# Values products one period later, the last values ahead of batch 0's projection, and the residual of the last batch placed by VectorE

### Which function is being tuned?

```python
def _layernorm(x, axis=-1, eps=1e-05):
    m = jnp.mean(x, axis=axis, keepdims=True)
    v = jnp.var(x, axis=axis, keepdims=True)
    return (x - m) / jnp.sqrt(v + eps)

def _L0_xattn_ref(query_tokens, key_or_value_tokens, mask, Wq, bq, Wk, bk, Wv, bv, Wo, bo):
    b, s, d = query_tokens.shape
    h, dh = (16, 16)
    def proj(x, W, bias):
        y = jnp.einsum('bsd,ed->bse', x, W) + bias
        return y.reshape(b, -1, h, dh).transpose(0, 2, 1, 3)
    q = proj(query_tokens, Wq, bq)
    k = proj(key_or_value_tokens, Wk, bk)
    v = proj(key_or_value_tokens, Wv, bv)
    scores = jnp.einsum('bhqd,bhkd->bhqk', q, k) / jnp.sqrt(jnp.float32(dh))
    scores = jnp.where(mask[:, None, :, :] == 0, jnp.float32(-1000000000.0), scores)
    attn = jax.nn.softmax(scores, axis=-1)
    out = jnp.einsum('bhqk,bhkd->bhqd', attn, v)
    out = out.transpose(0, 2, 1, 3).reshape(b, s, d)
    return jnp.einsum('bsd,ed->bse', out, Wo) + bo

def _L0_ffn_ref(lhs, rhs):
    lhs_scale = _absmax_scale(lhs, (2,))   # max(amax, 1e-12) / 127
    rhs_scale = _absmax_scale(rhs, (0,))
    q_lhs = jnp.clip(jnp.round(lhs / lhs_scale), -127.0, 127.0).astype(jnp.int8)
    q_rhs = jnp.clip(jnp.round(rhs / rhs_scale), -127.0, 127.0).astype(jnp.int8)
    acc = jax.lax.dot_general(q_lhs, q_rhs, (((2,), (0,)), ((), ())), preferred_element_type=jnp.int32)
    return acc.astype(jnp.float32) * lhs_scale * rhs_scale

# x, ctx: (16, 256, 256)
x = x + jnp.tanh(g_xattn[0]) * _L0_xattn_ref(_layernorm(x), ctx_1024, mask, Wq, bq, Wk, bk, Wv, bv, Wo, bo)
x = x + jnp.tanh(g_ffn[0]) * _L0_ffn_ref(_layernorm(x), rhs)
```

### What was edited?

Every values product but those of groups 0, 6 and 7 goes four slots later, to slot 4g + 14, and the copy of its result out of PSUM goes with it. After the loop the last values product (group 7) stands ahead of the strips' transposes and batch 0's projection, and the last two strips are transposed and normalised in one part instead of two. VectorE copies batch 1's residual into the PSUM banks, ahead of the projection, in place of TensorE's products with the identity; GpSimd prepares it before the output weights. ScalarE takes both halves of the last attention copy, and its squares of batch 0 come after them. VectorE still finds batch 0's amplitude and rounds it, after the last normalisation.

```diff
--- before.py
+++ after.py
@@ -29,8 +29,8 @@
 S2_BANKS = 4
 PROBS = 3 * G
 LAG = 6
-VALUES_AFTER = 10
-LATE_VALUES = (0,)
+VALUES_AFTER = 14
+EARLY_VALUES = (0,)
 EPS = 1e-5
 QMAX = 127.0
 AMIN = 1e-12
@@ -141,7 +141,7 @@
         max_bank = [s1[(G * g + PAIR - 2) % S1_BANKS][:, 0] for g in range(GROUPS)]
 
         values_bank = [mix] * (GROUPS - 1) + [s1[1]]
-        strip_bank = [s1[0], s1[1], s1[0], mix, s1[2]]
+        strip_bank = [s1[0], s1[1], s1[0], s1[2]]
         attn_bank = {(0, 0): s1[2][:, 0], (0, 1): s1[2][:, 1], (1, 0): s1[0][:, 0]}
         last_bank = [s1[1][:, 0], mix[:, 0]]
         o_bank = [[s2[0], s2[1]], [s2[2], s2[3]]]
@@ -158,7 +158,7 @@
         def mean_column(b, t):
             return o_bank[b][t].rearrange("p t s -> p (t s)")[:, D:D + 1]
 
-        names = """pick_ready max_cleared wk_loaded wq_loaded wv_loaded wo_loaded params_loaded rows_loaded rhs_loaded
+        names = """residual_placed pick_ready max_cleared wk_loaded wq_loaded wv_loaded wo_loaded params_loaded rows_loaded rhs_loaded
             consts_ready ident_ready ones_ready gates_ready
             stats_done moments_done var_ready rstd_ready xn_ready x_transposed xt_ready
             k_projected k_hi_ready k_lo_ready q_projected q_hi_ready q_lo_ready v_projected v_ready
@@ -184,10 +184,10 @@
             return G * g + G
 
         def values_slot(g):
-            return G * g + VALUES_AFTER + (2 if g in LATE_VALUES else 0)
-
-
-        PARTS = ((0, 0, (0, 1)), (0, 1, (2, 3)), (1, 0, (0, 1)), (1, 1, (2,)), (1, 1, (3,)))
+            return G * g + VALUES_AFTER - (2 if g in EARLY_VALUES else 0)
+
+
+        PARTS = ((0, 0, (0, 1)), (0, 1, (2, 3)), (1, 0, (0, 1)), (1, 1, (2, 3)))
         STRIPS = {0: HEADS, 1: HEADS + 3}
         RHS_AMAX_SLOT = 13
         SPREAD_SLOT = 24
@@ -314,6 +314,7 @@
                 pool.tensor_scalar(xc[b][:, :, D], x_mean[b][:], 1.0, 0.0, ALU.mult, ALU.add).then_inc(sm["xc_ready"], 1)
 
             prepare_x(0)
+            prepare_x(1)
             pool.wait_ge(sm["wo_summed"], 1)
             pool.tensor_scalar(wo_mean[:], wo_sum[:], gates[:, 0:1], 1.0 / D, ALU.mult, ALU.mult).then_inc(sm["wo_mean_ready"], 1)
             pool.wait_ge(sm["wo_mean_ready"], 2)
@@ -321,7 +322,6 @@
                 pool.tensor_scalar(wo_centred[:, d, 0:D], wo_in[:, d], gates[:, 0:1], wo_mean[:, d:d + 1],
                                    ALU.mult, ALU.subtract).then_inc(sm["wo_ready"], 1)
             pool.tensor_scalar(wo_centred[:, :, D], wo_mean[:], 1.0, 0.0, ALU.mult, ALU.add).then_inc(sm["wo_ready"], 1)
-            prepare_x(1)
             pool.wait_ge(sm["centred_ready"], T)
             pool.wait_ge(sm["mean2_ready"], T)
             for t in range(T):
@@ -388,6 +388,9 @@
                 act.wait_ge(sm["last_transposed"], 1)
                 act.activation(attn_t[1][:, 1, 0:P], last_bank[0][:, 0:P], ACT.Identity,
                                bias=param[:, 7:8]).then_inc(sm["last_ready_a"], 1)
+                act.wait_ge(sm["last_transposed"], 2)
+                act.activation(attn_t[1][:, 1, P:2 * P], last_bank[1][:, 0:P], ACT.Identity,
+                               bias=param[:, 7:8]).then_inc(sm["last_ready_b"], 1)
 
             def evacuate_first_y():
 
@@ -408,6 +411,7 @@
                         act.wait_ge(sm["centred_ready"], t + 1)
                     else:
                         act.wait_ge(sm["amax_done"], T * b + t + 1)
+                        act.wait_ge(sm["squares_done"], T + t)
                     act.activation(squares[:, t], residual(b, t), ACT.Square,
                                    accum_out=square_sum[b][:, t:t + 1]).then_inc(sm["squares_done"], 1)
 
@@ -440,7 +444,7 @@
             high_q(1, 0)
             for n in range(SLOTS):
                 for g in range(GROUPS - 2):
-                    if n == max_slot(g + 2):
+                    if n == (max_slot(g + 3) if g not in EARLY_VALUES else values_slot(g) + 1):
                         evacuate_strip(g)
                 for g in range(GROUPS):
                     if n == max_slot(g):
@@ -458,10 +462,10 @@
             evacuate_strip(6)
             evacuate_attn(0, 0)
             evacuate_attn(0, 1)
-            sum_squares(0)
             evacuate_strip(7)
             evacuate_attn(1, 0)
             evacuate_last()
+            sum_squares(0)
             sum_squares(1)
             evacuate_first_y()
             evacuate_y(1, 0)
@@ -536,12 +540,6 @@
                                       heads[:, t, :, 0:R], inv[:, t].unsqueeze(2).broadcast_to([P, G * len(gs), R]),
                                       ALU.mult).then_inc(sm["attn_ready"], 1)
 
-            def evacuate_last():
-
-                dve.wait_ge(sm["last_transposed"], 2)
-                dve.tensor_scalar(attn_t[1][:, 1, P:2 * P], last_bank[1][:, 0:P], param[:, 7:8], None,
-                                  ALU.add).then_inc(sm["last_ready_b"], 1)
-
             def sum_bias():
                 dve.wait_ge(sm["out_bias_ready"], 1)
                 dve.tensor_reduce(bias_sum[:], out_bias[:], AXX, ALU.add).then_inc(sm["bias_summed"], 1)
@@ -549,6 +547,14 @@
             def sum_wo():
                 dve.wait_ge(sm["wo_loaded"], 16)
                 dve.tensor_reduce(wo_sum[:], wo_in[:], AXX, ALU.add).then_inc(sm["wo_summed"], 1)
+
+            def place_last_residual():
+
+                dve.wait_ge(sm["probs_ready"], HEADS)
+                dve.wait_ge(sm["xc_ready"], (T + 1) * B)
+                for t in range(T):
+                    dve.tensor_copy(o_bank[B - 1][t].rearrange("p t s -> p (t s)")[:, 0:D + 1],
+                                    xc[B - 1][:, t]).then_inc(sm["residual_placed"], 1)
 
             def centre():
                 dve.wait_ge(sm["xc_ready"], T + 1)
@@ -636,13 +642,12 @@
                     sum_wo()
             normalise(0)
             normalise(1)
+            place_last_residual()
             normalise(2)
+            normalise(3)
             centre()
-            normalise(3)
             find_amax(0)
-            normalise(4)
             find_step(0)
-            evacuate_last()
             round_rows(0)
             find_amax(1)
             find_step(1)
@@ -712,14 +717,14 @@
             def transpose_rhs():
 
                 pe.wait_ge(sm["rhs_rounded"], DH)
-                pe.wait_ge(sm["strips_ready"], 3)
+                pe.wait_ge(sm["strips_ready"], 2)
                 transpose(rhs_bank, rhs_round, sm["rhs_transposed"])
 
             def spread_rhs_scale():
 
                 pe.wait_ge(sm["rhs_diag_ready"], DH)
                 pe.wait_ge(sm["ones_ready"], 1)
-                pe.wait_ge(sm["strips_ready"], 4)
+                pe.wait_ge(sm["strips_ready"], 3)
                 for f in range(DH):
                     last = pe.matmul(spread_bank[:, f * P:(f + 1) * P], ones[:], rhs_diag[:, f], start=True, stop=True)
                 last.then_inc(sm["rhs_spread"], 1)
@@ -798,9 +803,9 @@
                     pe.wait_ge(sm["q_lo_ready"], 2 * B)
                 elif g < GROUPS - 1:
                     pe.wait_ge(sm["strips_ready"], g)
-                    if g == 3:
+                    if g == 2:
                         pe.wait_ge(sm["rhs_q_ready"], 1)
-                    elif g == 4:
+                    elif g == 3:
                         pe.wait_ge(sm["rhs_scale_ready"], 1)
                 else:
                     pe.wait_ge(sm["attn_ready"], T * 2)
@@ -817,7 +822,7 @@
                     pe.wait_ge(sm["s1_reduced"], HEADS)
                 elif n == 2:
                     pe.wait_ge(sm["attn_ready"], T)
-                elif n == 4:
+                elif n == 3:
                     pe.wait_ge(sm["attn_t_ready"], DH)
                 for t in range(T):
                     for i, g in enumerate(gs):
@@ -836,39 +841,35 @@
                 last.then_inc(sm["attn_transposed"], 1)
 
             def transpose_last(t):
-                pe.wait_ge(sm["attn_ready"], T * 4 + t + 1)
+                pe.wait_ge(sm["attn_ready"], T * 3 + t + 1)
                 pe.transpose(last_bank[t][:, 0:P], attn[B - 1][:, t, P:2 * P], ident[:]).then_inc(sm["last_transposed"], 1)
 
             def with_mean(b, t):
                 return o_bank[b][t].rearrange("p t s -> p (t s)")[:, 0:D + 1]
-
-            def start_last_residual():
-
-                pe.wait_ge(sm["probs_ready"], HEADS)
-                pe.wait_ge(sm["xc_ready"], (T + 1) * B)
-                for t in range(T):
-                    pe.matmul(with_mean(B - 1, t), ident[:], xc[B - 1][:, t], start=True, stop=False)
 
             def project_out(b, p):
                 if b == 0 and p == 0:
                     pe.wait_ge(sm["wo_ready"], DH + 1)
                     pe.wait_ge(sm["probs_ready"], HEADS - 2)
+                elif b == B - 1:
+                    pe.wait_ge(sm["residual_placed"], T)
                 pe.wait_ge(sm["attn_t_ready"], 2 * b + p + 1)
                 for t in range(T):
```

(19 more changed lines are left out.)

### What does the profiler show before the change?

The page is one execution under the profiler, slowest core; times in us unless marked ns, Lnnn a source line. Parts: engine busy times, 40 slices in busy tenths (PEclk is TensorE's granted clock), DMA queues, the critical chain, the costliest instruction groups (busy, mean ns, idle before and its releaser), DMA issues.

```text
span 68.9 us, 1394 instructions; the slowest of 8 cores (67.3 to 68.9 us)
## 1 busy us (share of the span) xinstructions
PE 56.9 (83%) x496; PEld 41.5 (60%) x496; DVE 42.6 (62%) x104; ACT 35.8 (52%) x80; POOL 26.2 (38%) x51
## 2 busy tenths in 40 slices
PE   5996699789999997989897997989998999957000
PEld 5995688465766674737565582756657748843000
DVE  0045547998939699876859376692534479776800
ACT  3410055233325877695969779595995272344000
POOL 5946000570000000091004991006999489267100
PEclk9999999999999999999999999999999999999995
DMA  0779997885627764786000000000000000000440
GB/s 0 167 224 285 236 362 257 305 281 193 211 75 218 246 225 121 269 303 225 10 0 0 0 5 0 0 10 0 0 0 0 0 0 10 0 0 5 152 152 19
DMA packets 7065, 7.86 MB, mean 114 GB/s; under 512 B 912, under 2 KB 5648, under 8 KB 7056
## 3 DMA queue, kind: packets, MB, share of 16 engines
q1 hardware_dynamic: 6480, 7.34, 33.1%
q10 hardware_dynamic: 576, 0.40, 1.8%
HBM read 3.02 MB, written 0.52 MB: 51 GB/s over the span
## 4 chain that ended last, share of the span: by engine, by line
PE 56%; DVE 15%; ACT 10%; DMA 5%; issue 5%; POOL 1%; DVEq 1%; ACTq 0%
PE mix L809 11%; PE s L748 7%; PE s L772 5%; DMA x_in<-in_x 5%; PE s L660 5%; ACT probs L362 5%; PE s L858 4%; PE s L789 4%; PE s L777 3%; DVE xn L489 3%; DVE neg_max L524 3%; PE mix L691 3%; PE s L824 2%; DVE stats L479 2%; DVE q_lo L494 2%
## 5 line engine op out<-in xcount | busy, mean ns | idle before, releaser
L524 DVE TENSOR_REDUCE neg_max<-s 128x2 f32<-128x512 f32 x32 | 20.6, 688 | 7.5 <-PE s L748 6.8
L362 ACT ACTIVATE probs<-s 128x512 f32<-128x512 f32 x32 | 16.6, 604 | 1.8 <-PE s L777 1.6
L809 PE MATMUL mix<-probs,v_ones 128*32 128x256 f32 x112 | 7.5, 385 | 1.9 <-ACT probs L362 1.9
L748 PE MATMUL s<-k_stack,q_stack 64*128 64x256 f32 x64 | 7.9, 322 | 0.6 <-DVE neg_max L524 0.5
L748 PEld LDWEIGHTS s<-k_stack,q_stack 64*128 64x128 f32 x64 | 4.9, 185 | 4.3 <-issue 2.9
L772 PE MATMUL s<-max_row,pick 64*128 64x512 f32 x32 | 7.4, 451 | 0.0
L698 PE MATMUL s<-const-bfloat16-1.0 128*128 128x128 bf16 x66 | 6.6, 287 | 0.8 <-PEq L1000 0.8
L698 PEld LDWEIGHTS s<-const-bfloat16-1.0 128*128 128x128 bf16 x66 | 6.3, 136 | 0.8 <-issue 0.7
L777 PEld LDWEIGHTS s<-q_stack,k_stack 64*128 64x128 f32 x64 | 6.2, 185 | 0.6
L777 PE MATMUL s<-q_stack,k_stack 64*128 64x256 f32 x64 | 6.4, 276 | 0.0
L291 POOL TENSOR_SCALAR rhs_diag<-ident,rhs_amax 128x128 f32<-128x128 f32 x2 | 0.7, 372 | 13.9 <-DVE rhs_amax L518 13.9
(11 more groups left out here) (120 smaller groups left out, 97.7 us busy)
## 6 DMA issues: line engine op xcount, KB each, us to landing
k_stack<-k_hi SPq DMA_DIRECT2D x8, 128.0 KB, 2.5
k_stack<-k_lo SPq DMA_DIRECT2D x8, 128.0 KB, 2.1
q_stack<-q_lo SPq DMA_DIRECT2D x8, 128.0 KB, 2.4
q_stack<-q_hi SPq DMA_DIRECT2D x6, 128.0 KB, 2.1
x_in<-in_x SPq DMA_DIRECT2D x2, 256.0 KB, 5.2
ctx_in<-in_ctx_t SPq DMA_DIRECT2D x2, 256.0 KB, 5.5
mask_in<-in_mask SPq DMA_DIRECT2D x2, 256.0 KB, 6.9
out<-res SPq DMA_DIRECT2D x3, 128.0 KB, 2.2
```

The source lines that it names most:

```text
L362: act.activation(probs[:, i % PROBS], s2[i % S2_BANKS][:], ACT.Exp, scale=SCALE).then_inc(sm["probs_ready"], 1)
L524: dve.tensor_reduce(neg_max[:, g, :, c], s1[i % S1_BANKS][:], AXX, ALU.max, negate=True).then_inc(sm["s1_reduced"], 1)
L748: last = pe.matmul(s1[(i + j) % S1_BANKS][:, qt], qs[b][rows, f, c, qt * P:(qt + 1) * P], ks[b][rows, f, c], start=True, stop=not masked)
L809: last = pe.matmul(values_bank[g][STRIP * j:STRIP * (j + 1), 0], va[b][:, kt, h + j], probs[:, (G * g + j) % PROBS, kt], start=(kt == 0), ...
```

### How fast was the old version?

| what | before |
|---|---|
| time, median of 3 runs | 70.0 us (69.88 to 70.21) |
| the profiled execution's own time | 70.68 us |
| its span, slowest core | 68.9 us (cores 67.3 to 68.9) |
| granted TensorE clock of the cores | 0.979 to 0.998 |
| TensorE matmul busy | 56.9 us (83%) |
| VectorE busy | 42.6 us (62%) |
| ScalarE busy | 35.8 us (52%) |
| GpSimd busy | 26.2 us (38%) |

### What did the forecast say?

The prediction took TensorE to bound the loop, idling mostly in waits for exponentials. It summed 0.9 + 1.6 - 1.0 = 1.5 us from the loop and 0.4 us after it to 1.9 us, 70.0 to 68.1 us, range 67.3 to 69.2.

### What happened to the run time?

New time over old: 0.972, so faster.

The changed kernel takes 68.1 us (median of 4 runs, 67.73 to 68.47) against 70.03 us (69.88 to 70.21) for the one before; the ratio is 0.972 with an interval of 0.966 to 0.978. The range and the point of the prediction held. The spans of the eight cores fell from 67.95 us to 65.79 us in the mean.

The account below looks back on a forecast made before the run.

Parts of the forecast that it names:

- 1.5 us from the loop: Loop: ends 1.5 us sooner, from 0.9 us at slot 14 plus 1.6 us of waits minus 1.0 us at slot 34.
- neither VectorE nor ScalarE became the limit there: Loop: VectorE needs 2.72 us and ScalarE about 2.9 us per period, so neither should limit once TensorE needs 3.4.
- The product moved out of the loop's early part: Loop: slot 14 loses its 1.07 us product, gaining about 0.9 us; slot 34 gets one, costing 1.0 us.
- forecast 0.9: Slot 14, emptied of its product: VectorE then limits, and its 0.99 us idle before four maxima allows about 0.9 us gain.
- forecast 1.0: Slot 34, where the loop runs dry: the product that comes back costs 1.0 us of TensorE.
- The waits' share: Loop, groups 2 to 5: values products' waits for their own group's last exponentials go, giving 1.6 us.
- the term of 0.4 us: After the loop: batch 1's amplitude no longer waits 0.43 us for the last projection; only about 0.4 us of TensorE's gain arrives.
- The feared case: Batch 0's late chain delays batch 1's amplitude 1.5 us more, loop gives only 1 us: 70.5 us; slower by over 0.5%: 0.04.
- the identity products' 1.03 us: After the loop: TensorE loses the identity products, 1.03 us, and one transpose stage; only about 0.4 us of its gain arrives.
- that chain as the same: From batch 1's amplitude on, the end is the same chain as before, with no gain or loss.

### Why was the prediction right, and where a step was off?

The prediction was 68.1 us, 1.5 us from the loop and 0.4 us from the stages behind it. The measured time is 68.1 us against 70.03 us.

- **The main cause is that TensorE no longer waits for the exponentials of the group that it multiplies next.** In the kernel before, each values product of groups 1 to 5 stood one slot behind its group's last exponential, and TensorE idled 0.30 to 0.47 us in front of each, 1.9 us in all, in a stage where it was the limit. In the changed kernel the product stands four slots later and that idle time is 0.0; TensorE is busy 14.25 of the 14.28 us of the four stages of groups 2 to 5, so neither VectorE nor ScalarE became the limit there, as forecast. The loop, from the first values product to that of group 6, went from 23.57 to 22.15 us. With this part of the change alone the kernel took 74.05 us against 75.73 us, in runs with a lower granted clock (0.84 in the mean instead of 0.97 to 1.00). With the waits taken away in another way, by exponentials over a quarter of the columns (the rest left out) and no product moved, the loop got 1.94 us shorter at that clock, where the waits had been 1.60 us; the rest lies in the same five stages, since each wait also breaks an overlap of about 0.07 us between TensorE's products that the idle column does not count.
- **The product moved out of the loop's early part is no gain, as forecast.** The stage that lost a product got 0.90 us shorter (forecast 0.9), since VectorE's maxima limit it then (VectorE is busy 3.17 of its 3.39 us, and TensorE waits 0.41 us for them); the stage that got it, where TensorE was busy 3.44 of 3.48 us, got 1.02 us longer (forecast 1.0). The waits' share came to 1.52 us (forecast 1.6). Together 1.40 us of a forecast 1.5 us.
- **What the forecast did not say is what a smaller shift would do.** Moved two slots instead of four the products lose their waits too, all but 0.3 us, but the kernel took 76.3 us against 75.73 us, again at the lower clock: the wait for maxima ahead of the scores by query went from 0.5 to 2.0 us, because the product had been what TensorE did while VectorE freed the score banks. At the full clock the loop took 24.32 us against 23.57 us; the waits together explain 0.3 us of that, and the rest was not taken apart.
- **After the loop the mechanism was right and its size too small: the term of 0.4 us measured 0.81 us.** The forecast had VectorE start to centre batch 0 some 1.5 us later against the loop's end, and then stay busy for 2.9 us up to batch 1's amplitude (`amax`, the greatest absolute value of each row, which sets the int8 step). It was 1.34 us and 2.76 us. In the kernel before, 4.92 us lay between the two, so the forecast's own figures leave 0.5 us and not 0.4 us, and the measured ones 0.82 us. VectorE does set the start of that amplitude: with 1.03 us of TensorE's identity products put back, it started at the same 8.07 us after group 6's values product. The feared case, that batch 0's late work on VectorE delays this amplitude and the loop gives back only 1 us, for 70.5 us, did not come: the amplitude came 0.81 us earlier and the loop gave 1.42 us.
- **That the identity products' 1.03 us was TensorE's gain of which a part arrives is wrong at the full clock.** There, residual on TensorE or on VectorE, the stages are equal to 0.01 us, so the whole 0.81 us comes from the new order: the last values product ahead of batch 0's projection, one part for the last two strips instead of two, the last copies both on ScalarE. Which of these gives how much was not tried. At the lower clock, where the last projection takes 1.23 us instead of 1.03 us and VectorE's rounding and maxima take the same, the placement is worth 0.54 us of 1.24 us.
- **A loss of 0.12 us in the last stage was not forecast.** The forecast took that chain as the same. The change makes ScalarE's second square of batch 1 wait for the end of its own first; without that wait, with a buffer of its own for batch 1, the second square started 0.37 us after the first instead of 0.56 us, and the last stage was 0.20 us shorter (6.11 us against 6.31 us at the lower clock). The sum of the loop, the stage after it and this one, 1.42 + 0.81 - 0.12 = 2.11 us, agrees with the mean fall of the spans, 2.16 us; the medians of the time differ by 1.9 us, within their interval. So by stages the forecast of 1.9 us was 0.1 us too much in the loop and 0.3 us too little behind it, and that the point of 68.1 us was met exactly is partly luck.

### What carries over to other kernels?

When an engine that limits a software-pipelined loop waits a little in front of one product each round, let that product fall one whole round behind its producer, if the buffers allow it (12 probability tiles did): a shift by half a round took the product here from the place where it covers another engine's work, and the wait came back there. The idle column can give less than a wait costs. Count the drain: a product that leaves the fill of the loop comes back in full at its end. Work taken from an engine pays only up to the next engine's chain, and which engine that is can change with the granted clock, so compare stages at one clock. A wait for an engine's own operation before, put in for a shared buffer, cost 0.19 us here; a second buffer took it away.

### What did the runs show of the hardware?

The granted TensorE clock was the surprise. In the runs of the result every core had 0.97 to 1.00 of the full 2.4 GHz; in the other runs, made for the experiments, most cores had 0.84 in the mean of the span, and the same kernel before took 75.73 us in place of 70.03 us. On core 4 of the kernel before with its values products two slots later it was 1.00 in the first 10 us, with TensorE 85% busy, 0.84 from 10 to 20 us and 0.81 from 30 to 50 us, with TensorE 94 and 91% busy (start:end, length, busy times in the order PE, PEld, DVE, ACT, POOL, then the granted clock):

```profile
0.00:10.00 10.00, 8.54 (x71) 8.10 (x72) 3.57 (x10) 2.44 (x5) 4.56 (x14) 1.00 0.80 204
10.00:20.00 10.00, 9.37 (x44) 6.75 (x44) 7.64 (x20) 3.68 (x9) 2.23 (x5) 0.84 0.70 243
30.00:50.00 20.00, 18.14 (x184) 11.68 (x184) 12.22 (x20) 14.38 (x30) 6.41 (x12) 0.81 0.11 34
```

Neither of the clock's two levels, 1.2 and 2.4 GHz, is 0.81 of the full speed. The Trainium skill's page "TensorE: Matmul & The Clock Gate", section "Seeing it yourself", knows a third state, a peak-current limit of 13/16 that takes a whole die of four cores. The 0.81 of these rows agrees with 13/16 (0.8125). That it takes the whole die does not: in that same run, cores 6 and 7 had 1.00 and 0.99 while cores 4 and 5 of the same die had 0.84:

```profile
core 4: 74.1 us, clock 0.839
core 5: 74.0 us, clock 0.840
core 6: 68.2 us, clock 1.000
core 7: 69.1 us, clock 0.988
```

Also measured: a ScalarE operation that waits for its own predecessor's accumulated result starts 0.56 us after it instead of 0.37 us (squares of 128x256 f32, from start to start, with and without the wait).
